# Four joints of a four-layer graph kernel: factor turns, a spread of e, first scores, last row sums

**Profile.** The page is one execution under the profiler, slowest core; times in us unless marked ns, Lnnn a source line. Parts: engine busy times, 40 slices in busy tenths (PEclk is TensorE's granted clock), DMA queues, the critical chain, the costliest instruction groups (busy, mean ns, idle before and its releaser), DMA issues.

```text
span 833.0 us, 15661 instructions
## 1 busy us (share of the span) xinstructions
PE 790.9 (95%) x4673; PEld 637.9 (77%) x4673; DVE 643.6 (77%) x1869; ACT 480.6 (58%) x935; POOL 406.4 (49%) x451
## 2 busy tenths in 40 slices
PE   9899999999999999999999989678899999999995
PEld 7688788879879878878878878668777676766662
DVE  5768768867867867867867875799699999579896
ACT  1354444444444445444544544499899998378873
POOL 0354444444444444444444443101877777159996
PEclk9999999999999999999999999856999999999998
DMA  7021131132022022022032000290133234144422
GB/s 254 26 76 55 49 101 57 44 101 70 31 101 71 30 101 84 17 101 79 22 101 94 6 26 26 84 384 6 34 102 101 88 111 126 61 121 143 143 81 63
DMA packets 50865, 70.18 MB, mean 84 GB/s; under 512 B 3793, under 2 KB 22033, under 8 KB 50705
## 3 DMA queue, kind: packets, MB, share of 16 engines
q1 hardware_dynamic: 50400, 69.65, 25.7%
q10 hardware_dynamic: 432, 0.15, 0.1%
HBM read 52.98 MB, written 16.81 MB: 84 GB/s over the span
## 4 chain that ended last, share of the span: by engine, by line
PE 69%; DVE 11%; ACT 8%; issue 7%; POOL 3%; DMA 1%; DVEq 0%; POOLq 0%; SPq 0%; ACTq 0%
PE bank L1513 19%; PE bank L1517 10%; PE bank L1518 9%; PE bank L1519 9%; PE wide L1513 7%; PE bank L1740 3%; ACT zT L900 2%; ACT AT L900 2%; PE bank L1753 2%; PE bank L1523 2%; PE wide L1753 1%; PE wide L1519 1%; PE wide L1517 1%; PE wide L1518 1%; DVE F_ L1147 1%
## 5 line engine op out<-in xcount | busy, mean ns | idle before, releaser
L1517 PE MATMUL bank<-c_hi,conv_hi 128*128 128x256 f32 x416 | 123.2, 296 | 1.2 <-POOL c_lo L674 1.2
L1518 PE MATMUL bank<-c_lo,conv_hi 128*128 128x256 f32 x416 | 117.4, 282 | 0.0
L680 POOL TENSOR_TENSOR AT_lo<-AT,AT_hi 128x512 fp32r<-128x512 f32 x64 | 82.0, 1305 | 72.5 <-ACT AT_hi L804 72.5
L1519 PE MATMUL bank<-c_hi,conv_lo 128*128 128x256 f32 x416 | 117.2, 282 | 0.0
L1517 PEld LDWEIGHTS bank<-c_hi,conv_hi 128*128 128x128 f32 x416 | 78.8, 189 | 8.3 <-issue 7.3
L1518 PEld LDWEIGHTS bank<-c_lo,conv_hi 128*128 128x128 f32 x416 | 78.7, 189 | 0.7
L1519 PEld LDWEIGHTS bank<-c_hi,conv_lo 128*128 128x128 f32 x416 | 78.7, 189 | 0.0
L728 POOL TENSOR_SCALAR zT<-AT,c,d 128x512 f32<-128x512 f32 x64 | 56.6, 889 | 29.4 <-PE bank L1740 19.0
L1212 DVE SCALAR_TENSOR_TENSOR nT<-trT,ghT 128x512 f32<-128x512 f32 x16 | 11.1, 692 | 71.2 <-ACT trT L859 71.2
L719 POOL TENSOR_TENSOR AT<-AT,hidT 128x512 f32<-128x512 f32 x32 | 40.8, 1275 | 49.2 <-ACT hidT L892 49.2
L663 POOL TENSOR_TENSOR x_lo<-x1T,x_hi 128x512 fp32r<-128x512 f32 x16 | 22.0, 1377 | 78.8 <-ACT x1T L800 78.8
(11 more groups left out here) (313 smaller groups left out, 2324.2 us busy)
## 6 DMA issues: line engine op xcount, KB each, us to landing
adj<-adj_t SPq DMA_DIRECT2D x23, 1024.0 KB, 7.0
xk<-x_tok SPq DMA_DIRECT2D x16, 256.0 KB, 2.9
xT<-x_fm SPq DMA_DIRECT2D x16, 256.0 KB, 3.1
x_dram<-c1w SPq DMA_DIRECT2D x16, 256.0 KB, 2.0
wh_dram<-whk SPq DMA_DIRECT2D x16, 256.0 KB, 2.1
ebc<-ei_dram SPq DMA_DIRECT2D x16, 256.0 KB, 3.3
whk<-wh_dram SPq DMA_DIRECT2D x16, 256.0 KB, 2.6
hp_dram<-nT SPq DMA_DIRECT2D x16, 256.0 KB, 2.1
```

The source lines that it names most:

```text
L680: pool.tensor_tensor(ATp[1][:, c, :], AT[:, c, :], ATp[0][:, c, :].bitcast(F32), ALU.subtract).then_inc(s_al, 1)
L1517: pe.matmul(out_, w[0], x[0], start=start, stop=False)
L1518: pe.matmul(out_, w[0], x[1], start=False, stop=False)
L1519: return pe.matmul(out_, w[1], x[0], start=False, stop=stop)
```

**Old kernel.**

| | before |
|---|---|
| time, median of 3 (lowest to highest) | 835.37 us (834.35 to 836.63) |
| profiled execution: its time, its span | 834.77 us, 833.0 us |
| TensorE busy / weight loads | 790.9 us (95%) / 637.9 us |
| VectorE, ScalarE, GpSimd busy | 643.6, 480.6, 406.4 us |
| mean granted TensorE clock | 0.971 |

**Task.**

```python
def L1(x):                                   # second layer
    x_conv = relu(bn2(conv17(relu(bn1(conv1(x)))) + x))
    s = x @ w_se.T + b_se                    # three columns
    dist = |s_n|^2 + |s_m|^2 - 2 s_n.s_m
    x_nmp = (exp(-dist) * 1) @ relu(x @ w_msg.T + b_msg)
    return gru(concat(x_conv, x_nmp), x)

def L2(h, adj):                              # third layer
    Wh = h @ W.T;  ei = Wh @ a1;  ej = Wh @ a2
    att = ei[:, :, None] + ej[:, None, :]
    att = bn(att, g1, b1)                    # statistics over batches and j, for each i
    att = where(att >= 0, att, 0.2 * att)
    att = bn(att, g2, b2)
    att = softmax(att, axis=2) * adj
    return elu(bn(att @ Wh, g3, b3))
```

**Modification.** In the loop, the turn of the factors comes after four taps rather than three. The turn of the last batch's x2 and its copy move from the third spread of e to the fourth. Of the first batch's scores, chunks 2 and 3 stay with GpSimd and chunks 0 and 1 are made by VectorE, with a semaphore of their own (`s_zd`); the count on `s_z` drops by two from there on; two `keep_awake` matmuls between the turns of the first batch go, and the ones ahead of them become 46 rather than 36. In the last batch, the spread of the row sums stands between the third and the fourth matmul of the product rather than ahead of it.

```diff
         # GpSimd
-            for t in range(B):
+            for i, c in enumerate(TURNS[0:2]):
+                score(0, i, c)
+            for t in range(1, B):
                 for i, c in enumerate(TURNS):
-                    if t > 0 and c > 1:
+                    if c > 1:
                         leaky_sum(t, i, c)
                     score(t, i, c)
         # ScalarE
             for b in range(B):
                 stats_tiles(b)
-                if b == 2:
+                if b == 3:
                     x2_t(B - 1)
...
-                    if not (isinstance(b, int) and b == 0):
-                        act.wait_ge(s_z, C * (b - 1) + i + 1)
+                    if isinstance(b, int) and b == 1 and i > 1:
+                        act.wait_ge(s_zd, i - 1)
+                    elif isinstance(b, int) and b == 1:
+                        act.wait_ge(s_z, i + 1)
+                    elif not (isinstance(b, int) and b == 0):
+                        act.wait_ge(s_z, C * (b - 1) + i - 1)
         # VectorE
             for c in range(2):
                 third_leaky(0, c)
+                dve.wait_ge(s_mC, c + 1)
+                dve.wait_ge(s_st2, 1)
+                dve.tensor_scalar(zT[:, c, :], LT[:, c, :], c2[:, c:c + 1], d2[:, c:c + 1],
+                                  ALU.mult, ALU.add).then_inc(s_zd, 1)
         # TensorE
-                conv(0, 0, 3)
+                conv(0, 0, 4)
                 pe.wait_ge(s_F, S_STEPS * (t + 1))
                 for c in range(C):
                     ins = pe.transpose(bank[6][:, c * P:(c + 1) * P], F_[:, c * 48:c * 48 + P].bitcast(F32), ident[:])
                 ins.then_inc(s_Ft, 1)
-                conv(0, 3, TAPS)
+                conv(0, 4, TAPS)
...
-                if b == 2:
+                if b == 3:
                     pe.wait_ge(s_l3m, 4)
                     turn_x2(B - 1)
...
-            keep_awake(bank[3], 36)
+            keep_awake(bank[3], 46)
...
                 for i, k in enumerate(TURNS):
-                    if first and i > 0:
-                        keep_awake(bank[7], 2)
-                    pe.wait_ge(s_z, C * t + i + 1)
+                    if not first:
+                        pe.wait_ge(s_z, C * t + i - 1)
+                    elif i > 1:
+                        pe.wait_ge(s_zd, i - 1)
+                    else:
+                        pe.wait_ge(s_z, i + 1)
...
-            def third_product(t, first):
+            def third_product(t, first, last=False):
...
                 for c in range(C):
+                    if last and c == C - 1:
+                        shares_out(t)
                     pe.wait_ge(s_pa, C * t + c + 1)
...
             third_turn_back(B - 1, False)
-            shares_out(B - 1)
-            third_product(B - 1, False)
+            third_product(B - 1, False, True)
```

More of the change, by code:

```diff
@@ L398, in build @@
         s_z = sem("s_z")
+        s_zd = sem("s_zd")
         s_zt = sem("s_zt")
```

**Outcome.** New time over old: 0.9886, so faster.

The changed kernel takes 825.40 us, median of 6 runs (824.48 to 828.10), against 835.11 us (6 runs, 834.35 to 836.63): a ratio of 0.9886 with a 95% interval of 0.9868 to 0.9904, so 8 to 11 us less. The profiled execution went from a span of 833.0 to 822.7 us.

What follows compares the result with a forecast made beforehand. The prediction took TensorE to bound the main loop, with few waits. Its terms, 3.2 + 1.7 + 0.3 + 1.1 = 6.3 us off 835.4, gave 829.1 us, range 826.8 to 832.5.

Steps and rivals of the forecast that it cites:

- Turn of the factors: Main loop, sixteen turns: one more tap covers TensorE's waits of 3.4 us in thirteen of them; about 3.2 us go.
- The rival that a later turn slows the loop: Main loop: turn ends 0.6 us later, reaching TensorE in sixteen batches, costing 9.6 us: 838.7 us; chance of slower 0.04.
- Turn of x2: Statistics: third batch's spread came late and ScalarE stood; VectorE's statistics set the end; gain 1.7 us, at most 1.87.
- First scores: Before the first exponential: the last turn comes earlier, but ScalarE's six passes cap the gain at 1.0 us; 0.3 us taken.
- Last row sums: Behind the last turn back: the product now begins in TensorE's pause for the third masked chunk; 1.1 us.

**Why the prediction was wrong.**

The main cause of the gain is the turn of the factors: some 6.2 of the 10.3 us between the traces. With only that turn moved one tap later the kernel took 828.84 us against 834.14, some 5.4 us less (4.0 to 6.8), and a batch of the loop 30.6 us instead of 31.0.

- **Turn of the factors, forecast 3.2 us, measured 6.2: this is the step that failed.** The prediction saw rightly that the turn waited for VectorE's factors, that one tap covers the wait and that nothing behind the turn suffers. It took the size from the idle time that is drawn ahead of TensorE's matmuls, 3.4 us. These are drawn 0.28 us long while the next starts after 0.12, so an idle time begins only when the drawn end has passed, and each pause is 0.16 us longer than it looks. The starts show 5.4 us of pause removed, the weight loads' waits fell from 6.4 to 0.2 us, and fifteen periods of the loop lost 6.18 us (5.99 with the turn alone). The 0.8 us between the first and the last number have no cause shown: they lie spread over many other matmuls of the loop. For the same reason a tap is shorter than the prediction read it: three starts take 0.36 us, not three drawn lengths of 0.28 to 0.30. So one tap covers the pause only just, and with the turn after five taps the last of it went (1.94 us of distances instead of 2.40).
- The Trainium skill says on the page Perfetto Trace Analysis (section Tensor Engine Instruction) that the end of a TensorE instruction is estimated and not observed, and (section Identifying the Most-Contended Engine) that matmul busy time is a poor measure of how close a kernel is to the peak, and that the weight loads' busy share serves better. On the drawn end and on the matmuls this case agrees: the drawn ends hid 0.16 us of each pause, and the matmuls' busy time fell by 1.9 us while the kernel lost some 10. But the weight loads' busy time told no more of the gain (637.9 to 637.5 us); their wait for the factors did.
- **The rival that a later turn slows the loop** (838.7 us) did not come true. It put the turn 0.6 us later in each batch; but a tap takes 0.36 us and a pause of about that went, so the copies behind it hardly moved (VectorE waited 5.8 us for the turn, 5.5 before). With the turn after five taps they waited longer (VectorE 11.1 us) and the time stayed (ratio 0.9877 beside 0.9886).
- **Turn of x2, forecast 1.7 us and at most 1.87, measured 2.12.** The prediction was right that the late spread of e stopped ScalarE. It took the size from VectorE's waits, as VectorE was to set the end of the statistics, and that was wrong: VectorE takes four tiles in 2.46 us when they are ready and needed 2.70 only because it followed ScalarE. ScalarE sets the pace, and its stop fell from 2.30 to 0.24 us, which is the gain but for 0.06. The move was not run by itself; but from ScalarE's first statistics tile to VectorE's `d2` it took 51.88 us before the change, 51.82 with only the turn of the factors moved, and 49.76 to 49.81 in all four traces with the moved turn of x2.
- **First scores, forecast 0.3 us with a cap of 1.0, measured 1.63, of which 0.53 are the moved scores.** The cap was the 1.01 us that the first exponential waited for the row maximum behind ScalarE's passes. That wait came from TensorE's clock: in the trace before, the granted clock fell from 1.00 to 0.50 (2.4 to 1.2 GHz) in the midst of the first batch's turns, after an idle time of 2.24 us ahead of them. With only the turn of the factors moved, and the same first scores, the clock stayed at 2.4 GHz there, the exponential came right behind the passes, and from `d2` (VectorE's last step ahead of the scores) to the first exponential it took 6.28 us instead of 7.38. So 1.10 of the 1.63 us are the clock: luck of the one trace, or the work of the longer `keep_awake` ahead of the turns; no run decides between the two.
- **What the moved scores gained, 0.53 us.** ScalarE's passes begin 0.52 us sooner after `d2`, where the prediction had them begin later, as VectorE's added passes were to prolong GpSimd's first score. That score, which releases ScalarE, stands still during VectorE's two-operand passes; between the two passes there is now a scaling, and the score gets through there, in 1.14 us instead of 1.67, while the scaling waits (it ended 0.28 us behind a score of GpSimd each time). With both two-operand passes first, the score took 1.66 us, ScalarE started 2.03 us after `d2`, as before the change, and the exponential came 0.53 us later. The Trainium skill, SBUF — State Buffer (section SBUF: two separate sides), says that VectorE and GpSimd share a pair of ports that one of them holds for a whole instruction, and that a pass with two inputs from SBUF takes it. This agrees with the trace: GpSimd's two scores beside the passes took 2.57 us, against 0.77 for a single one in a later batch.
- **Last row sums, forecast 1.1 us, measured 0.36.** The pause for the masked chunk was used as forecast, but the product then met a second condition that the prediction did not look at: the load of Wh, which starts only at the end of the product before and had been hidden behind that pause and the row sums. With that load left out, the last product taking the Wh of the batch before, the stretch was 0.88 us shorter, 1.24 in all. The condition that had come second was now the last.

Together the four terms were 6.3 us and measured 10.3 in the traces: of the 4.0 us missing, 3.0 are the first term and 1.1 the clock of the trace before; the other three terms missed by +0.4, +0.2 and -0.7, which about cancel by luck. The medians, 9.7 us apart (8 to 11), can't tell whether the 1.1 us are in them. The range was also too narrow for four terms that had each been read from idle times.

**What to carry to other kernels.**

Price a short pause in a stream of matmuls by the distance between starts, or by the weight loads' wait, and multiply by how often it comes: idle time behind a drawn matmul is a lower bound, here 3.4 us of about 6. Before a wait behind TensorE is priced from one trace, look at the granted clock there: 1.1 us of the first scores' stretch were the clock. Before work is moved out of a pause, look at what else the instruction behind it waits for; a reload of a single buffer that starts when the last user ends is easily hidden before and bare after. Where VectorE and GpSimd work side by side, the order of VectorE's passes can decide when GpSimd's result comes, at the same sum of work.

**What the runs showed of the hardware.**

A scaling of 128x512 fp32 on VectorE beside GpSimd's scores over tiles of the same size took 0.80 to 0.99 us, and in each of four traces both scalings ended 0.28 us after a score of GpSimd had ended. GpSimd's first score, started 0.2 us after a two-operand pass of VectorE, took 1.14 us with a scaling behind that pass and 1.66 us with a second two-operand pass behind it.

The turns of the first batch started their matmuls 0.11 us apart at a granted clock of 2.4 GHz and 0.21 us apart at 1.2 GHz. The clock fell in the trace in which TensorE had been idle for 2.24 us ahead of them, and stayed in one with 1.32 us; that the idle time is the reason is not shown.

A turn of four 128x128 tiles on TensorE that started late by about 0.4 us in each batch cost the loop that much (31.0 us a batch instead of 30.6): no queue behind it made the pause good.
